# Other places in SBUF for the tiles that TensorE reads, in a four-batch attention and FFN kernel

**Trace summary.** How to read it: one execution, slowest core, us unless ns; L and a number is a source line. 1 busy time by engine, 2 the same in 40 slices (tenths; PEclk the granted TensorE clock), 3 DMA queues, 4 the chain that set the end, 5 groups by cost and what they waited for, 6 DMA issues and landing times.

```text
span 387.3 us, 8390 instructions
## 1 busy us (share of the span) xinstructions
PE 377.5 (97%) x2966; PEld 357.2 (92%) x2966; DVE 299.0 (77%) x982; ACT 233.2 (60%) x616; POOL 162.3 (42%) x260
## 2 busy tenths in 40 slices
PE   8899999999999999999999999999999999999996
PEld 7798789999899999999999999999999999999896
DVE  4798889889967889787767989787768876665644
ACT  1798787867544466766554466766554676664332
POOL 2113876874633344344443345246343333332232
PEclk9999999999999999999999999999999999999999
DMA  7999310000000200000000200000000000000000
GB/s 246 324 341 391 115 32 2 2 2 0 3 2 0 85 1 3 0 3 3 2 27 2 59 1 2 0 3 3 1 29 2 0 3 0 3 0 2 24 8 27
DMA packets 15193, 16.93 MB, mean 44 GB/s; under 512 B 1584, under 2 KB 14128, under 8 KB 15152
## 3 DMA queue, kind: packets, MB, share of 16 engines
q1 hardware_dynamic: 15152, 16.40, 13.0%
HBM read 15.34 MB, written 1.05 MB: 42 GB/s over the span
## 4 chain that ended last, share of the span: by engine, by line
PE 80%; DVE 11%; ACT 4%; POOL 2%; issue 2%; DVEq 0%; POOLq 0%
PE bank_qa L409 12%; PE bank_o L663 7%; PE bank_s L608 7%; PE bank_pt L628 7%; PE bank_u L644 7%; PE bank_s L409 5%; PE bank_o L667 4%; PE bank_s L616 3%; PE bank_u L648 3%; PE bank_s L526 3%; PE bank_pt L409 3%; PE bank_u L748 3%; PE bank_pt L556 2%; PE bank_pt L526 1%; PE bank_x L418 1%
## 5 line engine op out<-in xcount | busy, mean ns | idle before, releaser
L1318 POOL TENSOR_SCALAR prob<-prob,row_inv,valid_b 128x256 f32<-128x256 f32 x128 | 70.3, 559 | 84.9 <-DVE row_inv L1688 84.9
L1014 ACT ACTIVATE prob<-prob,row_min 128x256 f32<-128x256 f32 x128 | 64.2, 502 | 39.6 <-DVE row_min L1680 39.5
L1693 DVE TENSOR_TENSOR pt_lo<-bank_pt,pt_hi 128x512 fp32r<-128x512 f32 x64 | 43.9, 685 | 14.9 <-ACT pt_hi L967 14.9
L1680 DVE CUSTOM_DVE_ANT_0 prob<-bank_s,masked 128x256 f32<-128x256 f32 x128 | 48.5, 417 | 0.9 <-ACT masked L996 0.6
L1329 POOL TENSOR_TENSOR act_lo<-act_raw,act_hi 128x256 fp32r<-128x256 f32 x32 | 24.2, 755 | 44.3 <-ACT act_hi L1081 44.2
L967 ACT ACTIVATE pt_hi<-bank_pt 128x512 fp32r<-128x512 f32 x64 | 37.6, 587 | 4.0 <-PE bank_pt L628 3.8
L628 PE MATMUL bank_pt<-ident,prob 128*128 128x128 f32 x256 | 39.2, 274 | 0.4 <-POOL prob L1318 0.3
L608 PE MATMUL bank_s<-cxT_hi,qa_hi 128*128 128x256 f32 x128 | 37.9, 319 | 0.0
L409 PE MATMUL bank_qa<-xt_hi,a_hi 128*128 128x256 f32 x126 | 35.6, 283 | 0.0
L409 PE MATMUL bank_qa<-xt_lo,a_hi 128*128 128x256 f32 x126 | 35.5, 282 | 0.0
L409 PE MATMUL bank_qa<-xt_hi,a_lo 128*128 128x256 f32 x126 | 35.5, 282 | 0.0
(11 more groups left out here) (325 smaller groups left out, 1196.3 us busy)
## 6 DMA issues: line engine op xcount, KB each, us to landing
wq_raw<-in_wqT SPq DMA_DIRECT2D x4, 512.0 KB, 7.9
wo_raw<-in_wo SPq DMA_DIRECT2D x4, 512.0 KB, 8.4
w_raw<-in_w12T SPq DMA_DIRECT2D x2, 704.0 KB, 7.7
gate_raw<-in_gateT SPq DMA_DIRECT2D x2, 576.0 KB, 7.6
up_raw<-in_upT SPq DMA_DIRECT2D x2, 576.0 KB, 9.4
down_raw<-in_downT SPq DMA_DIRECT2D x2, 576.0 KB, 11.2
x<-in_x SPq DMA_DIRECT2D x4, 256.0 KB, 6.1
guT<-in_guT SPq DMA_DIRECT2D x4, 256.0 KB, 3.5
```

What stands on the lines that cost most here:

```text
L1014: act.activation(row, row, ACT.Exp, scale=-1.0, bias=row_min[:, h % 2, t:t + 1], accum_out=row_sum[:, h % 2, t:t + 1]).then_inc(S["s_exp"], 1)
L1318: pool.tensor_scalar(row, row, row_inv[:, h % 2, t:t + 1], valid_b[:, 0:1], ALU.mult, ALU.mult).then_inc(S["s_norm"], 1)
L1680: dve.tensor_tensor_reduce(out=prob[:, h % 2, t, :], in0=src[:, t * T:(t + 1) * T], in1=masked[:, :], scale=1.0, scalar=3.0e38, op0=ALU.ad ...
L1693: dve.tensor_tensor(pt_lo[:, :, cols], bank["pt"][:, :].rearrange("p (s t) -> p s t", s=2), f32(pt_hi[:, :, cols]), ALU.subtract).then_inc ...
```

**Timings so far.**

- median of 3 runs: 388.93 us
- profiled execution, its own time: 389.01 us
- its span in the trace: 387.3 us
- granted TensorE clock, mean: 0.999
- PE busy: 377.5 us (97%), 2966 matmuls
- PEld busy (weight loads): 357.2 us (92%)
- DVE / ACT / POOL busy: 299.0 / 233.2 / 162.3 us
- chain that ended last: PE 80%, DVE 11%, ACT 4%, POOL 2%, issue 2%

**Reference program.**

```python
x = x + smooth_quant(layernorm(x), gate_up=fside, down=ctx)            # int8-like, 256x256 products
x = x + bitlinear(sigmoid(xn @ q(w1).T) * (xn @ q(w2).T), q(w3))       # ternary weights, 704 wide
q, k, v = xn @ Wq, ctx @ Wk, ctx @ Wv                                  # 16 heads of 128, 8 key/value heads
x = x + softmax(mask(q k^T / sqrt(128))) v @ Wo
x = x + mlp(xn; 1024 wide) + mlp(xn; 128 wide) * top2_weight(xn @ router.T)
```

**Change tried.** Only the order of allocation changes, with two small unused tiles put in for their size (`raw_between` 192 bytes, `first_between` 64 bytes). No instruction, shape or wait changes. Places modulo 256 bytes, worked out from the sizes of the tiles (small ones rounded up to 32 bytes), up to an offset common to all:

| product | weights (loaded) | before | after | streamed | before | after | streamed minus weights, before | after |
|---|---|---|---|---|---|---|---|---|
| queries | a_hi, a_lo | 128 | 0 | xt_hi, xt_lo | 128 | 192 | 0 | 192 |
| scores | qa_hi, qa_lo | 192 | 0 | cxT_hi, cxT_lo | 64 | 64 | 128 | 64 |
| turned probabilities | prob | 192 | 0 | ident | 128 | 64 | 192 | 64 |
| mixing | cx_hi, cx_lo | 64 | 0 | pt_hi, pt_lo | 192 | 64 | 128 | 64 |
| projection | ut_hi, ut_lo | 192 | 0 | c_hi, c_lo | 128 | 192 | 192 | 192 |
| gate, up | gate, up | 128 | 0 | yt_hi, yt_lo | 192 | 192 | 64 | 192 |
| down | act_hi, act_lo | 192 | 0 | down_hi, down_lo | 128 | 192 | 192 | 192 |
| bit layer, first | w12 | 128 | 0 | xt_hi, xt_lo | 128 | 192 | 0 | 192 |
| bit layer, second | act_hi, act_lo | 192 | 0 | w3 | 128 | 192 | 192 | 192 |

The diff, of which the moves of small statistics tiles are left out:

```diff
@@ -157,99 +157,71 @@
...
+        router = sb("router", [P, ND, 2 * NR], F32R)
         with ExitStack() as raw:
             wq_raw = sb("wq_raw", [P, H, D], F32, raw)
-            wo_raw = sb("wo_raw", [P, H, D], F32, raw)
             gate_raw = sb("gate_raw", [P, ND, FFN], F32, raw)
             up_raw = sb("up_raw", [P, ND, FFN], F32, raw)
+            sb("raw_between", [P, 48], F32, raw)
+            wo_raw = sb("wo_raw", [P, H, D], F32, raw)
             down_raw = sb("down_raw", [P, FFN_CHUNKS, D], F32, raw)
         a_lo = sb("a_lo", [P, H, ND, P], F32R)
-        c_lo = sb("c_lo", [P, H, D], F32R)
         gate_lo = sb("gate_lo", [P, ND, FFN], F32R)
         up_lo = sb("up_lo", [P, ND, FFN], F32R)
+        router_raw = sb("router_raw", [P, ND, NR])
+        lnq_mv = sb("lnq_mv", [P, NB, NT, 2])
+        root0 = sb("root0", [P, 2, NB, ND])
+        c_lo = sb("c_lo", [P, H, D], F32R)
         down_lo = sb("down_lo", [P, FFN_CHUNKS, D], F32R)
         c_hi = sb("c_hi", [P, H, D], F32R)
+        down_hi = sb("down_hi", [P, FFN_CHUNKS, D], F32R)
+        w3 = sb("w3", [P, BIT_CHUNKS, D], F32R)
+        xt_hi = sb("xt_hi", [P, ND, T], F32R)
+        xt_lo = sb("xt_lo", [P, ND, T], F32R)
...
+        cxT_hi = sb("cxT_hi", [P, T], F32R)
+        cxT_lo = sb("cxT_lo", [P, T], F32R)
+        ident = sb("ident", [P, P])
+        ones = sb("ones", [P, P])
...
         a_hi = sb("a_hi", [P, H, ND, P], F32R)
         gate_hi = sb("gate_hi", [P, ND, FFN], F32R)
         up_hi = sb("up_hi", [P, ND, FFN], F32R)
-        down_hi = sb("down_hi", [P, FFN_CHUNKS, D], F32R)
         RAW, HI, LO = (gate_raw, up_raw, down_raw), (gate_hi, up_hi, down_hi), (gate_lo, up_lo, down_lo)
-        router_raw = sb("router_raw", [P, ND, NR])
-        router = sb("router", [P, ND, 2 * NR], F32R)
         router_hi, router_lo = router[:, :, 0:NR], router[:, :, NR:2 * NR]
...
         w12 = sb("w12", [P, ND, 2 * BIT], F32R)
-        w3 = sb("w3", [P, BIT_CHUNKS, D], F32R)
...
-        ident = sb("ident", [P, P])
-        ones = sb("ones", [P, P])
...
+        cx_hi = sb("cx_hi", [P, 2, I], F32R)
+        cx_lo = sb("cx_lo", [P, 2, I], F32R)
...
         x = sb("x", [P, NB, NT, D])
...
         masked = sb("masked", [P, T])
...
-        xt_hi = sb("xt_hi", [P, ND, T], F32R)
-        xt_lo = sb("xt_lo", [P, ND, T], F32R)
...
         with ExitStack() as shared:
             gu = sb("gu", [P, 2, D], F32, shared)
         qT = sb("qT", [P, 4, D], BF16)
         cx = sb("cx", [P, 2, I])
         cxT = sb("cxT", [P, T])
         qw = sb("qw", [P, 4, D])
...
-        root0 = sb("root0", [P, 2, NB, ND])
...
-        lnq_mv = sb("lnq_mv", [P, NB, NT, 2])
...
         wscale = sb("wscale", [P, D])
         hs = sb("hs", [P, NT, D])
         xn = hs
         act1 = hs[:, :, I:2 * I]
...
-        cx_hi = sb("cx_hi", [P, 2, I], F32R)
-        cx_lo = sb("cx_lo", [P, 2, I], F32R)
-        cxT_hi = sb("cxT_hi", [P, T], F32R)
-        cxT_lo = sb("cxT_lo", [P, T], F32R)
...
         guT = sb("guT", [P, ND, 2 * I])
...
         logits = qw[0:2 * NR, 0, :]
...
         with ExitStack() as first:
             w3_raw = sb("w3_raw", [P, 8, D], F32, first)
             w12_raw = sb("w12_raw", [P, ND, 2 * BIT], F32, first)
             sb("unused", [P, BIT_CHUNKS - 1, D], F32, first)
+            sb("first_between", [P, 16], F32, first)
             wkT = sb("wkT", [P, PAIRS, P], F32, first)
             wvT = sb("wvT", [P, PAIRS, P], F32, first)
...
@@ -260,12 +232,36 @@
         act_hi = sb("act_hi", [P, 3, T], F32R)
         act_lo = sb("act_lo", [P, 3, T], F32R)
         sig = sb("sig", [P, 3, T])
...
         pt_hi = sb("pt_hi", [P, 2, 2 * T], F32R)
...
         yt_hi = sb("yt_hi", [P, ND, T], F32R)
         yt_lo = sb("yt_lo", [P, ND, T], F32R)
...
         pt_lo = sb("pt_lo", [P, 2, 2 * T], F32R)
...
         ut_hi = sb("ut_hi", [P, 2 * T], F32R)
         ut_lo = sb("ut_lo", [P, 2 * T], F32R)
...
         S = {}
...
```

More of the change, by code:

```diff
@@ L155, in prep_before @@
             return max([j + 1 for j in range(k) if PREP_BANKS[j] == PREP_BANKS[k]], default=0)
+        router = sb("router", [P, ND, 2 * NR], F32R)
         with ExitStack() as raw:
             wq_raw = sb("wq_raw", [P, H, D], F32, raw)
-            wo_raw = sb("wo_raw", [P, H, D], F32, raw)
             gate_raw = sb("gate_raw", [P, ND, FFN], F32, raw)
             up_raw = sb("up_raw", [P, ND, FFN], F32, raw)
+            sb("raw_between", [P, 48], F32, raw)
+            wo_raw = sb("wo_raw", [P, H, D], F32, raw)
             down_raw = sb("down_raw", [P, FFN_CHUNKS, D], F32, raw)
         a_lo = sb("a_lo", [P, H, ND, P], F32R)
-        c_lo = sb("c_lo", [P, H, D], F32R)
         gate_lo = sb("gate_lo", [P, ND, FFN], F32R)
         up_lo = sb("up_lo", [P, ND, FFN], F32R)
+        router_raw = sb("router_raw", [P, ND, NR])
+        lnq_mv = sb("lnq_mv", [P, NB, NT, 2])
+        root0 = sb("root0", [P, 2, NB, ND])
+        c_lo = sb("c_lo", [P, H, D], F32R)
         down_lo = sb("down_lo", [P, FFN_CHUNKS, D], F32R)
         c_hi = sb("c_hi", [P, H, D], F32R)
+        down_hi = sb("down_hi", [P, FFN_CHUNKS, D], F32R)
+        w3 = sb("w3", [P, BIT_CHUNKS, D], F32R)
+        xt_hi = sb("xt_hi", [P, ND, T], F32R)
+        xt_lo = sb("xt_lo", [P, ND, T], F32R)
+        lnq_rstd = sb("lnq_rstd", [P, NB, NT])
+        ln_mv = sb("ln_mv", [P, NT, 2])
+        ln_ve = sb("ln_ve", [P, NT])
+        ln_rstd = sb("ln_rstd", [P, NT])
+        cxT_hi = sb("cxT_hi", [P, T], F32R)
+        cxT_lo = sb("cxT_lo", [P, T], F32R)
+        ident = sb("ident", [P, P])
+        ones = sb("ones", [P, P])
+        scores8 = sb("scores8", [P, NT, NR])
+        half_exp = sb("half_exp", [P, 2, NB, ND])
+        amax0 = sb("amax0", [P, 2, NB, ND])
         a_hi = sb("a_hi", [P, H, ND, P], F32R)
@@ L174, in build @@
         up_hi = sb("up_hi", [P, ND, FFN], F32R)
-        down_hi = sb("down_hi", [P, FFN_CHUNKS, D], F32R)
         RAW, HI, LO = (gate_raw, up_raw, down_raw), (gate_hi, up_hi, down_hi), (gate_lo, up_lo, down_lo)
-        router_raw = sb("router_raw", [P, ND, NR])
-        router = sb("router", [P, ND, 2 * NR], F32R)
         router_hi, router_lo = router[:, :, 0:NR], router[:, :, NR:2 * NR]
-        scores8 = sb("scores8", [P, NT, NR])
         w12 = sb("w12", [P, ND, 2 * BIT], F32R)
-        w3 = sb("w3", [P, BIT_CHUNKS, D], F32R)
-        ident = sb("ident", [P, P])
-        ones = sb("ones", [P, P])
-        half_exp = sb("half_exp", [P, 2, NB, ND])
+        cx_hi = sb("cx_hi", [P, 2, I], F32R)
+        cx_lo = sb("cx_lo", [P, 2, I], F32R)
         x = sb("x", [P, NB, NT, D])
-        mask8 = sb("mask8", [P, T], U8)
-        valid_b = sb("valid_b", [P, 1])
         masked = sb("masked", [P, T])
[L194 to L197, removed]
-        xt_hi = sb("xt_hi", [P, ND, T], F32R)
-        xt_lo = sb("xt_lo", [P, ND, T], F32R)
         with ExitStack() as shared:
@@ L207, in build @@
         qw = sb("qw", [P, 4, D])
-        amax0 = sb("amax0", [P, 2, NB, ND])
-        ratio0 = sb("ratio0", [P, 2, NB, ND])
-        root0 = sb("root0", [P, 2, NB, ND])
-        lnq_stats = sb("lnq_stats", [P, NB, NT, 6])
-        lnq_mv = sb("lnq_mv", [P, NB, NT, 2])
[L214 to L222, removed]
         wscale = sb("wscale", [P, D])
@@ L262, in build @@
         sig = sb("sig", [P, 3, T])
+        ratio0 = sb("ratio0", [P, 2, NB, ND])
         pt_hi = sb("pt_hi", [P, 2, 2 * T], F32R)
+        top8 = sb("top8", [P, NT, NR])
+        top_d = sb("top_d", [P, NT, 2])
+        top_w = sb("top_w", [P, NT, 2])
         yt_hi = sb("yt_hi", [P, ND, T], F32R)
         yt_lo = sb("yt_lo", [P, ND, T], F32R)
+        rowmax = sb("rowmax", [P, 4])
+        qscale = sb("qscale", [P, 2, 4])
+        qrecip = sb("qrecip", [P, 4])
+        row_min = sb("row_min", [P, 2, NT])
         pt_lo = sb("pt_lo", [P, 2, 2 * T], F32R)
+        lnq_stats = sb("lnq_stats", [P, NB, NT, 6])
         ut_hi = sb("ut_hi", [P, 2 * T], F32R)
         ut_lo = sb("ut_lo", [P, 2 * T], F32R)
+        mask8 = sb("mask8", [P, T], U8)
+        valid_b = sb("valid_b", [P, 1])
+        ln_stats = sb("ln_stats", [P, NT, 6])
+        amax1 = sb("amax1", [P, 2])
+        ratio1 = sb("ratio1", [P, 2])
+        sis = sb("sis", [P, 2])
+        warm = sb("warm", [P, 2])
+        row_sum = sb("row_sum", [P, 2, NT])
+        row_inv = sb("row_inv", [P, 2, NT])
+        gsum = sb("gsum", [P, 6])
+        gam = sb("gam", [P, 6])
+        inv = sb("inv", [P, 3])
+        magic = sb("magic", [P, 1])
+        comb = sb("comb", [P, NT])
         S = {}
```

**Effect.** Run time stayed within half a per cent, down by 0.44%.

The changed kernel takes 387.40 us, the median of 5 runs (386.64 to 387.79), against 388.90 us before (5 runs, 388.76 to 389.31): a ratio of 0.9956, 95% interval 0.9945 to 0.9967. It is faster by 1.5 us, where 2.9 us were forecast. The profiled execution was the quickest of the five: 386.64 us, with a span of 384.9 us against 387.3, at a granted clock of 0.999 as before.

What follows compares the result with a forecast made beforehand. TensorE was taken to set the time. Distance terms gave some 2 us, the weights' own place up to 6 us more; the likeliest case was put between, 3 us, hence 386.0 us, range 379.0 to 390.2.

Steps and rivals of the forecast that it cites:

- TensorE sets the time, so spacing goes almost whole to the end: Whole kernel: TensorE is busy 377.5 of 387.3 us, so changed matmul spacing goes almost whole to the end.
- The first bit product and the queries leave distance 0 and gain 1.5 us: Queries (384 matmuls) and first bit product (about 170): 2 to 3 ns allowed per matmul, 1.5 us.
- 64 is the good distance; gate and up lose 2.2 us at 192: FFN gate and up: 432 matmuls going from 64 to 192 lose 5 ns each, 2.2 us.
- The rival: 192 is simply bad, only gate and up move, losing 2.2 us: 391.1 us; any slower result had chance 0.19.
- Scores and mixing gain 2.9 us from going to 64: Attention: scores gain 384 x 5 ns = 1.9 us, mixing 336 x 3 ns = 1.0 us, from going to 64.
- Down and projection keep their distance and do not move: FFN down and attention projection: distance kept, so no gain or loss was counted.
- The weights' own place may bring up to 6 us more: Some 1,300 more matmuls: weights now at 0 instead of 128 or 192 bring back up to 5 ns each, 6 us.
- The terms of distance: Scores, mixing, queries and first bit product gaining, gate and up losing: some 2 us gained if only distance counts.

**Why the prediction was right in its sign and its range, and wrong in its terms.**

**The main cause.** In a stream of float32r matmuls of 256 columns with a weight load for each, the distance in bytes from the place of the weights to that of the streamed tile, modulo 256, sets how often they follow each other every 113 ns and how often every 118 to 120 ns. The change took queries and the first bit product from distance 0 to 192, gate and up from 64 to 192 and the scores from 128 to 64; over the whole trace the first bit product went from 119.2 to 113.7 ns, the queries from 119.1 to 116.7, gate and up from 116.3 to 115.0. With every streamed tile at distance 0, the weights where the change put them modulo 256 and the same instructions, the kernel took 391.73 us; as changed, 387.40 us; as changed with all tiles 64 bytes further, 387.09 us; before, 388.90 us. In a kernel of matmuls alone, in groups of twelve, with all other engines idle, a distance of 192 ran at 113 to 114 ns in ten of twelve groups, 64 in two of twelve, 0 and 128 in none.

**"TensorE sets the time, so spacing goes almost whole to the end": right in kind, too hopeful in size.** TensorE was 97% busy before and after. Spacing times count for each product (queries 0.9 us, first bit product 1.0, gate and up 0.6, scores 0.5, down 0.4, second bit product 0.2, projection 0.1) makes 3.6 us. The time from the first matmul's start to the last one's fell by 2.4 us (382.41 to 380.05), and the median time by 1.5 us. Part became waits: the distances over 130 ns, those of 512 columns left out, hold 1.0 us more than before (58.4 against 57.4). The down product shows it: its spacing fell by 1.8 ns x 216 = 0.4 us, its time with waits rose from 26.5 to 26.7 us. The 2.4 us are more than the 1.5 because the profiled execution was the quickest of its five (386.64 us against a median of 387.40).

**"The first bit product and the queries leave distance 0 and gain 1.5 us": right, and a little too small.** They gained 1.0 and 0.9 us of spacing. With that one move made in the kernel before, both went to 116.2 ns, from 119.1 and 119.2, and the kernel took 388.19 us against 389.01. That difference in time alone is not clear of the noise (ratio 0.9970 to 1.0005); the spacings carry the point.

**"64 is the good distance; gate and up lose 2.2 us at 192": wrong, and this step failed.** It was read from one stretch in which gate and up ran at 113 ns at distance 64. Over the whole trace they ran at that pace in only 36% of cases, mean 116.3 ns. At 192 it became 66%, 115.0 ns, a gain of 0.6 us. With the streamed tiles of gate and up alone put back to 64 it was 8%, 117.5 ns. The rival, that 192 is a bad distance and the time goes to 391.1 us, rested on the same 2.2 us and fell with them; its other half, that 64 would do nothing for the scores, came close (they gained 0.5 us).

**"Scores and mixing gain 2.9 us from going to 64": wrong, from the same step.** Scores went from 118.5 to 117.3 ns, 0.5 us, and mixing did not move from 233 ns per 512 columns. In matmuls alone distance 64 gave 118 ns in ten of twelve groups.

**"Down and projection keep their distance and do not move": right for projection (116.9 and 116.6 ns), wrong for down.** Down stayed at 192 and its share of the quick pace (up to 115 ns) went from 34% to 68%. With the streamed tiles of gate and up back at 64, and no tile of its own moved, it fell to 32%: the share also depends on what runs around it, in a way that the runs do not explain.

**"The weights' own place may bring up to 6 us more": nothing came of it.** With all tiles 64 bytes further the gain stood, and in matmuls alone weights at 0, 64, 128 and 192 made no difference. The terms of distance add up to 2.2 us; the forecast of 386.0 us leaned some 0.7 us further towards this term, which is half of the 1.4 us by which it came out too low.

**How much was luck.** The sign and the range came out with two terms wrong in opposite directions: scores and mixing were put 2.4 us too high, gate and up 2.8 us too low. The errors nearly cancelled. The part that was reasoned rightly is that TensorE's spacing sets the time and that distance 0 was worth leaving.

**What the pages say.** The Trainium skill, "SBUF — State Buffer", section "Who interferes with whom", gives TensorE two independent read ports, one for the streamed operand and one for weight loads, and says that only the port pair of VectorE and GpSimd causes contention. The measurement decides, and here the two reads of TensorE are not free of each other's addresses: the same matmuls followed each other every 113 or every 120 ns when only the places differed, with VectorE and GpSimd idle. The Trainium skill, "TensorE: Matmul & The Clock Gate", section "Back-to-back issue gap", has 262 cycles of a 2.4 GHz clock for 256 columns, as the gap of a matmul without its weight load; an estimate from that figure is 109 ns. The quickest pace of a stretch seen here for float32r, a weight load with each, is 113 ns, at a granted clock of 1.00. Whether something in the memory collides, and what, was not measured; the runs show the pattern, not its parts.

**What to carry to other kernels.**

When back-to-back matmuls with a weight load each are the limit, compare their start-to-start distance at one shape over the whole trace, not in one stretch: two paces side by side (here 113 and 118 to 120 ns) make places in SBUF worth a trial. Try float32r tiles that are streamed 256 columns at a time 192 bytes behind their weights modulo 256, and keep them off 0 and 128; here all at 0 cost 4.3 us of 387. At 512 columns no place tried made a difference. Expect less than spacing times count, since a part turns into waits, and not every product at 192 becomes quick: the projection stayed at 31%.

**What the runs showed of the hardware that was not expected.**

- The pace has levels. At 192 bytes a group of twelve settles at 113 ns or stays at 118 ns, and which of the two came out the same in each repeat of the same sequence (behind three 128-column transposes 113, behind four 118, three times each). Their number alone does not decide: behind four of them too, where another group stood ahead of these, the first six at 192 reached 113 ns.
- The sign of the distance matters: 192 and 64 lie equally far from 0 modulo 256, and gave the quick pace in ten and in two of twelve groups.
- Copies by VectorE and ScalarE beside the matmuls hardly moved the slow distances: 119 to 121 ns at 0 and 128 with them, 117 to 120 ns without.
- The first matmul behind a float32 transpose of 128 columns is followed only after 200 to 207 ns, at every place of the grid; in the changed kernel the scores begin with such a gap wherever they stand right behind such a transpose, 56 times (as at 172.00 to 172.20 us).
